# Routing of the second expert layer, moved into the attention stage

### What is the reference?

```python
x = x + 0.5 * ffn(layernorm(x))
x = x + attention(layernorm(x))       # 16 heads of 16, scores times a decay, softmax
x = x + 0.5 * ffn(layernorm(x))

def ffn(x):                           # 8 experts, 2 for each token
    top, idx = top_k(x @ router_w + router_b, k=2)
    gate = softmax(top)
    # tokens are sorted by expert; each expert's rows:
    y = (silu(rows @ we_gate[e]) * (rows @ we_up[e])) @ we_down[e]
    # each token's two rows, times their gates, are added up
```

### What was edited?

Attention gets a `route_order` for each unit of 256 tokens: eight kinds of plan items, one per step, which with the `sum` before them make nine stages. They normalise the unit's rows while they are still in `ob`, turn them, take the logits, pick the experts, rank the tokens and scatter the rows into `xs`. The tables that result (`P`, `EX`, `M`, `first`, `fin`) are held in a `Routes` object that the second layer reads. The second layer skips the routing loop; it loads and splits its weights through four staging places instead of two, and VectorE splits them behind the table of blocks. The first layer routes as before.

```diff
+    def route_order(self, b, t2):
+        for kind in ("r_stats", "r_newton", "r_center", "r_turn", "r_logits", "r_pick", "r_rank", "r_place"):
+            yield from (None, (kind, b, t2))
...
             if late:
-                yield from advance(late)
+                for item in advance(late):
+                    yield item
+                    if item[0] == "sum":
+                        route.append((item, self.route_order(*item[1:])))
+            yield from routing()
...
# tensor, attention
+            if kind == "r_turn":
...
+                w.wait_ge(*self.r_normed.at(u + 1))
+                for k in range(2):
+                    for t in range(2):
+                        ins = e.transpose(to[:, 256 * k + 128 * t:256 * k + 128 * t + 128], self.RX[:, u % 2, t, 128 * k:128 * k + 128], self.ident[:])
...
+            if kind == "r_logits":
+                w.wait_ge(*self.result("r_turn", *at))
+                w.wait_ge(*self.s_read.at(z - 2))
+                for t in range(2):
+                    for k in range(2):
+                        ins = e.matmul(bank[z % 3][:, E * t:E * t + E], self.rxT[:, k, 128 * t:128 * t + 128], self.rw[:, k, :], start=(k == 0), stop=(k == 1))
...
+            if kind == "r_rank":
...
+                w.wait_ge(*self.r_picked.at(4 * b + t2 + 1))
+                w.wait_ge(*self.s_read.at(z - 2))
+                e.matmul(of[:, 0:E], self.tri[:], self.O[:, 0, :], start=True, stop=True)
+                e.matmul(of[:, E:2 * E], self.tri[:], self.O[:, 1, :], start=True, stop=False)
+                e.matmul(of[:, E:2 * E], self.ones[:], self.O[:, 0, :], start=False, stop=True)
+                for t in range(2):
+                    ins = e.matmul(of[:, 2 * E:3 * E], self.ones[:], self.O[:, t, :], start=(t == 0), stop=(t == 1))
...
# scalar, attention: r_turn copies the turned rows to rxT, and
             if kind == "out":
...
+                w.wait_ge(*self.r_normed.at(4 * b + t2 - 1))
...
# vector, attention
+            if kind == "r_stats":
...
+                w.wait_ge(*self.summed.at(u + 1))
+                w.wait_ge(*self.r_normed.at(u))
+                for t in range(2):
+                    k = own.end(e.bn_stats(self.rst[:, t, :], self.ob[:, t2 % 2, 256 * t:256 * t + 256]))
...
+            if kind == "r_logits":
...
+                w.wait_ge(*self.r_picked.at(4 * b + t2))
+                k = own.end(e.tensor_tensor(self.lg[:], of, ..., ALU.add))
...
+                for t in range(2):
+                    k = own.end(e.max(self.m8[:, t, :], self.lg[:, t, :]))
...
+            if kind == "r_rank":
...
+                k = own.end(e.tensor_tensor(pr, ..., self.OH[:], ALU.mult))
+                w.wait_ge(*k)
+                e.tensor_reduce(self.routes.P[:, ...], pr, op=ALU.add, axis=AX.X).then_inc(self.s_read.sem, 1)
...
# gpsimd, attention
+            if kind == "r_newton":
...
+                w.wait_ge(*self.r_var.at(u + 1))
+                k = own.end(e.tensor_tensor(rs, ve, self.half[:, 0:2], ALU.pow))
...
+            if kind == "r_center":
...
+                w.wait_ge(*self.r_scattered[u % 2].at(64 * (u // 2)))
+                for t in range(2):
+                    ins = e.tensor_scalar(self.RX[:, u % 2, t, :], self.ob[:, t2 % 2, 256 * t:256 * t + 256], self.rmv[:, t, 0:1], self.rrs[:, t:t + 1], ALU.subtract, ALU.mult)
+                ins.then_inc(self.r_normed.sem, 1)
+            if kind == "r_pick":
...
+                w.wait_ge(*self.r_logits.at(u + 1))
+                if u:
+                    w.wait_ge(*self.s_taken("r_rank", (u - 1) // 4, (u - 1) % 4))
+                e.tensor_copy(self.routes.M[:, tt, :], self.m8[:, :, 0:2])
+                k = own.end(e.tensor_copy(self.routes.EX[:, tt, :], self.i8[:, :, 0:2]))
+                w.wait_ge(*k)
+                for t in range(2):
+                    for c in range(2):
+                        k = own.end(e.tensor_scalar(self.OH[:, t, c, :], self.misc[:, 0:E], self.routes.EX[:, 8 * b + 2 * t2 + t, c:c + 1], None, ALU.is_equal))
+                w.wait_ge(*k)
+                e.tensor_tensor(self.O[:], self.OH[:, :, 0, :], self.OH[:, :, 1, :], ALU.add).then_inc(self.r_picked.sem, 1)
+            if kind == "r_place":
...
+                w.wait_ge(*self.s_taken("r_rank", b, t2))
+                w.wait_ge(*self.r_scattered[u % 2].at(64 * (u // 2)))
...
+                for t in range(2):
+                    for c in range(2):
+                        e.indirect_dma_start(self.xs, bass.IndirectOffsetOnAxis(ap=self.idx[:, u % 2, t, c:c + 1], axis=0),
+                                             self.RX[:, u % 2, t, :], None).then_inc(self.r_scattered[u % 2].sem, 16)
...
# expert layer
         def weights(i):
-            w.wait_ge(*self.w_lo.at(i - 1))
-            e.dma_start(self.wst[:, i % 2], ...).then_inc(self.w_in[i % 2].sem, 16)
+            w.wait_ge(*self.w_lo.at(i - 3))
+            e.dma_start(self.wst[:, i % 4], ...).then_inc(self.w_in[i % 4].sem, 16)
+        if self.routed:
+            for i in range(24):
+                weights(i)
...
# expert layer, vector, behind the table of blocks
+        if self.routed:
+            for i in range(24):
+                self.split_weight(e, w, i)
```

More of the change, by code:

```diff
@@ L158, in __init__ @@
         ctx.close()
[L161 to L164, removed]
+        self.loaded = sig.new("m_loaded", 16 * (3 if self.routed else 8))
+        self.w_in = sig.ring("m_w_in", [16 * 6] * 4)
         self.padded = sig.new("m_padded", 16 * NR)
@@ L227, in weights @@
         def weights(i):
-            w.wait_ge(*self.w_lo.at(i - 1))
[L229 to L238, removed]
+            w.wait_ge(*self.w_lo.at(i - 3))
+            e.dma_start(self.wst[:, i % 4], self.shares[i][0].rearrange("(k p) n -> p k n", p=128)).then_inc(self.w_in[i % 4].sem, 16)
+        if self.routed:
+            for i in range(24):
+                weights(i)
+        else:
+            for dst, src in ((self.trif[:], self.cst["tri"]), (self.rw[:], self.wt["rw"].rearrange("(k p) n -> p k n", p=128)),
+                             (self.rb[:], self.wt["rb"].rearrange("(o n) -> o n", o=1).to_broadcast([128, E]))):
+                e.dma_start(dst, src).then_inc(self.loaded.sem, 16)
+            for g in range(XB):
+                load(g)
+            for g in range(NG + 4):
+                if g >= 5 and g + 3 < NG:
+                    load(g + 3)
+                if g == 5:
+                    weights(0)
+                if 5 <= g and g - 4 < 24:
+                    weights(g - 4)
         w.wait_ge(*self.pad_rows.at(1))
-        w.wait_ge(*self.consts.at(2))
+        w.wait_ge(*self.consts.at(1 if self.routed else 2))
         for x in range(self.NR):
@@ L246, in sync @@
         w.wait_ge(*self.w_hi.at(24))
[L247 to L250, removed]
+        if not self.routed:
+            w.wait_ge(*self.ranked.at(NG))
+            w.wait_ge(*self.xT_full.at(2 * NG))
+            for i in range(XB):
+                w.wait_ge(*self.scattered[i].at(128 * shares_of(NG, XB)[i]))
         w.wait_ge(*self.padded.at(16 * self.NR))
@@ L291, in tensor @@
         fence(w, self.begin)
-        w.wait_ge(*self.loaded.at(96))
-        for g in range(NG + 4):
+        w.wait_ge(*self.loaded.at(48 if self.routed else 96))
+        for g in range(0 if self.routed else NG + 4):
             if 0 <= (i := g - 2) < NG:
@@ L371, in scalar, with split_weight @@
         fence(w, self.begin)
-        for g in range(NG + 4):
+        def split_weight(i):
+            w.wait_ge(*self.w_in[i % 4].at(16 * (i // 4 + 1)))
+            e.activation(self.shares[i][1][0], self.wst[:, i % 4], ACT.Copy).then_inc(self.w_hi.sem, 1)
+        if self.routed:
+            for i in range(24):
+                split_weight(i)
+        for g in range(0 if self.routed else NG + 4):
             if 0 <= (i := g - 2) < NG:
@@ L388, in split_x @@
             e.activation(self.xgT[:, j % 3, 0], bank[j % 2][:, 0:256], ACT.Copy).then_inc(self.xg_hi.sem, 1)
-        for i in range(self.XB):
+        for i in range(0 if self.routed else self.XB):
             w.wait_ge(*self.scattered[i].at(128 * shares_of(NG, self.XB)[i]))
@@ L412, in vector @@
         region, iota8, iotap = self.misc[:, 0:NR], self.misc[:, 0:8], self.misc[:, 16:17]
-        base, first, fin = self.base, self.first, self.fin
+        first, fin = self.first, self.fin
         fence(w, self.begin)
-        w.wait_ge(*self.loaded.at(96))
-        e.tensor_copy(self.tri[:], self.trif[:])
-        e.memset(self.ones[:], 1.0).then_inc(self.consts.sem, 1)
         e.memset(self.zero[:], 0.0).then_inc(self.consts.sem, 1)
[L419 to L422, removed]
+        w.wait_ge(*self.loaded.at(48 if self.routed else 96))
+        if not self.routed:
+            base = self.base
+            e.tensor_copy(self.tri[:], self.trif[:])
+            e.memset(self.ones[:], 1.0).then_inc(self.consts.sem, 1)
```

(65 more changed lines are left out.)

181 lines of the change are left out of this document (134 added, 47 removed).

### Where does the old version spend its time?

The page is one execution under the profiler, slowest core; times in us unless marked ns, Lnnn a source line. Parts: engine busy times, 40 slices in busy tenths (PEclk is TensorE's granted clock), DMA queues, the critical chain, the costliest instruction groups (busy, mean ns, idle before and its releaser), DMA issues.

```text
span 6664.6 us, 112067 instructions
## 1 busy us (share of the span) xinstructions
PE 5572.3 (84%) x35596; PEld 3239.0 (49%) x35596; DVE 4381.9 (66%) x14029; ACT 3383.0 (51%) x4774; POOL 2957.3 (44%) x2325
## 2 busy tenths in 40 slices
PE   4459996489999999999999999999999643899771
PEld 4448885134444444444444444444444443788551
DVE  6555554277767777777777777777778455555453
ACT  1124442266666666666666666666676311444220
POOL 5630001555555555555556556556541366000445
PEclk9999998599999999999999999999999755999886
DMA  4423333333333333333333333333332243333555
GB/s 152 147 96 105 104 105 98 92 95 102 109 103 97 106 106 100 107 105 106 101 109 107 103 105 106 108 97 107 101 95 76 92 150 121 98 105 105 166 182 188
DMA packets 566701, 742.14 MB, mean 111 GB/s; under 512 B 98290, under 2 KB 482420, under 8 KB 566132
## 3 DMA queue, kind: packets, MB, share of 16 engines
q1 hardware_dynamic: 516980, 600.70, 30.7%
q0 software_dynamic: 49152, 134.28, 6.3%
HBM read 441.30 MB, written 293.34 MB: 110 GB/s over the span
## 4 chain that ended last, share of the span: by engine, by line
PE 58%; DVE 16%; POOL 9%; issue 9%; another core or an unknown queue 3%; ACT 3%; SPq 1%; DMA 1%; ACTq 0%; POOLq 0%; DVEq 0%
PE psum L1062 11%; PE psum L347 11%; PE psum L949 10%; PE psum L959 8%; PE psum L364 5%; DVE at_mx L1171 3%; POOL at_qs L1265 2%; PE psum L962 2%; POOL at_qs L1271 2%; DVE at_Sd L1166 2%; PE psum L336 2%; PE psum L355 2%; POOL at_pt L1271 2%; ACT at_pt L1100 1%
## 5 line engine op out<-in xcount | busy, mean ns | idle before, releaser
L1171 DVE TENSOR_REDUCE at_mx<-psum 128x4 f32<-128x512 f32 x3584 | 2226.8, 682 | 867.5 <-PE psum L949 859.3
L1125 ACT ACTIVATE at_P<-psum 128x1024 f32<-128x1024 f32 x2048 | 2036.4, 1022 | 661.0 <-PE psum L962 637.1
L949 PE MATMUL psum<-at_kst,at_qst 96*128 96x128 bf16 (+3 forms) x7168 | 1336.8, 293 | 135.7 <-DVE at_mx L1171 51.1
L959 PE MATMUL psum<-at_qst,at_kst 99*128 99x512 bf16 (+3 forms) x5120 | 1125.1, 317 | 62.8 <-ACT at_P L1125 61.9
L1062 PE MATMUL psum<-at_P,at_V 128*17 128x512 f32 x8192 | 1091.6, 605 | 0.0
L949 PEld LDWEIGHTS psum<-at_kst,at_qst 96*128 96x128 bf16 x7168 | 551.7, 98 | 1074.9 <-DVE at_mx L1171 505.1
L959 PEld LDWEIGHTS psum<-at_qst,at_kst 99*128 99x128 bf16 x5120 | 463.4, 98 | 339.8 <-ACT at_P L1125 89.4
L1277 POOL TENSOR_TENSOR at_Sd<-at_Sd,at_m 128x1024 f32<-128x1024 f32 x256 | 483.6, 1898 | 275.0 <-DVE at_m L1180 270.9
L630 POOL DMA_INDIRECT m2Y<-ys,m2yi x256 | 244.0, 953 | 745.8 <-DMA ys<-m2X 515.9
L962 PE MATMUL psum<-at_ident,at_Sd 128*128 128x128 f32 x2048 | 564.5, 276 | 0.0
L1166 DVE CUSTOM_DVE_ANT_0 at_Sd<-psum,at_Dm 128x128 f32<-128x128 f32 x2048 | 442.6, 286 | 113.0 <-PE psum L949 113.0
(11 more groups left out here) (246 smaller groups left out, 7970.4 us busy)
## 6 DMA issues: line engine op xcount, KB each, us to landing
parts<-at_pt SPq DMA_DIRECT2D x768, 128.0 KB
at_qst<-parts SPq DMA_DIRECT2D x1536, 64.0 KB
at_kst<-parts SPq DMA_DIRECT2D x256, 192.0 KB
m2X<-xs SPq DMA_DIRECT2D x272, 128.0 KB, 2.0
ys<-m2X SPq DMA_DIRECT2D x272, 128.0 KB
m1X<-xs SPq DMA_DIRECT2D x264, 128.0 KB, 2.1
ys<-m1X SPq DMA_DIRECT2D x264, 128.0 KB
at_kst<-parts SPq DMA_DIRECT2D x256, 128.0 KB
```

The lines of the kernel that those rows point to most:

```text
L949: ins = e.matmul(bank[(z + u) % 3][:, col - 512 * u:col - 512 * u + ln], self.qst[0:96, s, side, 128 * t:128 * t + 128], self.kst[0:96, s, ...
L959: e.matmul(slot[a % 2][:, q0:q0 + ln], self.kst[0:99, s, side, 128 * kb:128 * kb + 128], self.qst[0:99, s, 1 - side, q0:q0 + ln], start=Tr ...
L1125: e.activation(self.P[:, i % NP, :], slot[a % 2], ACT.Exp).then_inc(self.taken.sem, 1)
L1171: e.tensor_reduce(self.mx[:, p % 2, hh, 8 * o + 4 * u:8 * o + 4 * u + 4], of, op=ALU.max, axis=AX.X).then_inc(self.s_read.sem, 1)
```

### How long did it take before?

| | us |
|---|---|
| median of 3 runs | 6685.31 (6676.5 to 6696.01) |
| the profiled execution's own time | 6666.65 |
| its span | 6664.6 |
| TensorE (PE) busy in it | 5572.3 |
| VectorE (DVE) busy | 4381.9 |
| ScalarE (ACT) busy | 3383.0 |
| GpSimd (POOL) busy | 2957.3 |

### What did the forecast say?

It took the second expert layer's routing and attention, where TensorE is busy 59.2 of 60 us, to decide the time: 6685 - 316 saved in routing + 250 paid in attention = 6620 us, range 6480 to 6770.

### Did it help?

The kernel now needs 3.9% more time.

| | before | after |
|---|---|---|
| median, us | 6680.91 (6664.86 to 6696.01, 8 runs) | 6937.44 (6926.48 to 6952.23, 8 runs) |
| profiled execution, time and span, us | 6666.65, 6664.6 | 6930.39, 6928.5 |
| TensorE, VectorE, ScalarE, GpSimd busy, us | 5572.3, 4381.9, 3383.0, 2957.3 | 5632.4, 4335.1, 3387.3, 3328.4 |

The kernel became slower: ratio 1.0386, 95% interval 1.037 to 1.0402.

A forecast was written before the change was run, and what follows sets the result against it.

The forecast's parts named there:

- the other side: In attention, hand-overs to GpSimd stall TensorE 25 us a block, attention loses 400 us, 6770 us; slower had chance 0.28.
- the stretch of 428 us: Attention tail's end to first expert block fetch, without expert matmuls: estimated at 112 us after the change, 316 us saved.
- the tail: End of attention: the last 256 tokens go through nine dependent stages there, some 30 us.
- table, weights, padding and first fetches: Before the second layer's expert matmuls: block table about 22 us, weight loads some 33, padding stores and first fetches 25.
- attention pays 16 us a batch entry, 250 us: In attention, added routing work costs 16 us for each of 16 blocks, 250 us in sum.
- overflow: Attention's output-row stretch: 74 us of GpSimd work in 60; most of the 14 us too much becomes TensorE idle time.
- a unit costs GpSimd 9.3 us: In attention, four indirect DMAs, two centrings and about fifteen small operations add about 9.3 us per 256 tokens.
- TensorE's added 2.1 us a unit, 134 us: In attention, four transposes and nine small matmuls a unit, 134 us for 64 units, partly hidden in waits for GpSimd.

### Why was the prediction wrong?

The prediction said 6620 us, within 6480 to 6770, and gave faster a chance of 0.60; the kernel took 6937 us, 1.0386 times the time before (1.037 to 1.0402). It also named the other side, 6770 us; that had the right cause, the hand-overs to GpSimd, and too small a size, 25 us a batch entry.

**The main cause.** GpSimd's own time in attention. Attention lost 581.7 us, and the routing that left the second layer gave back 319.3. In one batch entry GpSimd is busy for 38.7 us more than before, and the batch entry takes 40.2 us longer. Every engine works through its plan in order, and GpSimd's new instructions stand in that order ahead of results for which TensorE and VectorE wait. The largest part is issuing the indirect scatters: one every 1.27 us, four a unit of 256 tokens, 20.3 us a batch entry. With these replaced by plain DMAs of another queue to fixed rows (not in the order of experts) the kernel fell by 304 us, from 1.0386 to 0.9931 of the time before; the issue of all 64 units' scatters is 325 us. With four arithmetic instructions of GpSimd, 4.84 us together, put at the place of those scatters, and no indirect DMA there, 243 of the 304 us came back (1.0295). Those two runs show that the time on GpSimd is the cost of the scatters, for four fifths of it. The remaining 61 us are not settled: the stand-ins are 17 us shorter in all, and waits of the next centring for the rows' DMA are nearly absent beside them (1.9 us in 3000 us of the trace, against 33.4), but no run told these apart from a cost of the scattered DMAs themselves.

The Trainium skill, "TensorE: Matmul & The Clock Gate", section "Architectural detail: the array is 16× 32×32, not 1× 128×128", says that the queues of ScalarE and VectorE are strictly first in, first out, and GpSimd's on each of its cores. The trace agrees: a centring that VectorE waits for started at 2751.00 us, behind 4.86 us of other centring that stands ahead of it in GpSimd's program, and VectorE stood for 4.42 us.

**Step: the stretch of 428 us shrinks to 112, 316 us saved. Right.** Measured between landmarks, from the last batch entry's first sum to the first expert fetch, 443.1 us became 123.8: 319.3 saved. Its parts moved against each other. From that sum to the landing of the last scatter it takes 60.5 us where the last load of before came 15.1 us after it, so the tail costs 45 us more and not 30; table, weights, padding and first fetches together take 63 us and not 80.

**Step: attention pays 16 us a batch entry, 250 us. This one failed: it paid 38.8 us, 581.7 us over 15 entries.** The term was built as an overflow: 74 us of GpSimd's work in a stretch of 60 us, 14 us too much, and only the overflow would become TensorE's idle time. GpSimd did not overflow. In the 60 us behind a first sum it is busy for 42.01 us; the routing of the four units spreads over 107 us, from the first sum at 2734.1 to the end of the last scatter at 2841.5. In the 120 us behind a first sum GpSimd is busy for 86.12 us and idle for 34, and TensorE all the same fell from 114.73 to 94.43 us busy. The work fitted and was paid, because others wait for what stands behind it in the order. Over the batch entry TensorE's idle time grew by 23.7 us and its busy time by 16.5. The full length of GpSimd's added work, some 46 us a batch entry as measured, would have been a better start than the overflow: 38.8 us of time were lost. The added matmuls make a part of these, 9.3 us of TensorE's busy time in a batch entry where the plain DMAs and deeper buffers have taken most stalls away, and the lower granted clock another, some 7 us.

**Step: a unit costs GpSimd 9.3 us. Too low.** It takes about 11.5 us: 1.8 for the reciprocal root, 2.4 for the two centrings, 1.9 for the picks, 5.4 for the placing. The scatter was taken at its busy time, 969 ns, without the 0.30 us between two issues: 1.2 us a unit. The rest of the difference is in the small operations and in the placing's cast and start.

**Step: TensorE's added 2.1 us a unit, 134 us, are partly hidden in its waits for GpSimd. Borne out for a second portion.** With that work done twice the time rose by 34 us. With the plain DMAs and deeper buffers, where TensorE waits less, the same doubling cost 98 us. What the first portion costs was not measured by itself.

**What the prediction left out: the buffers' depth.** One set of statistics and picks and two of the centred rows make VectorE wait for the centring of the unit before, 110.8 us of it in 3000 us. With all of them doubled the kernel gained 132 us (1.0188), and together with the plain DMAs 424 us (0.9752 of the time before), about the sum of the two. Even then attention takes 205 us more than before: in one batch entry 14.0 us, of which TensorE is busy for 9.3 and idle for 4.7.

**What stays open.** Moving the real scatters later, with deeper buffers, gave back only 98 us (35 steps later, where they fell among the gathers of the next batch entry) and 84 us (22 to 28 steps later, in a stretch where GpSimd idles), where plain DMAs in their stead gave 291. In the second, holes of about 10 us appeared in which VectorE and ScalarE waited for something unnamed, and TensorE for VectorE. So it is not shown that any place in this plan would make the scatters free, and a cost of the indirect DMAs that does not depend on the place is not excluded.

### What carries over to other kernels?

Work that is woven into another stage, on an engine that hands results to the others in program order, is priced at its full length until the plan shows what stands right behind it; a busy share of 48% is no room. An indirect DMA is priced by the distance between two issues and not by its busy time, and where it stands ahead of results that others wait for, most of that price is paid for the time alone: four plain instructions, 4.84 us in place of 5.1, cost four fifths as much. A wait that looks one unit back turns each such delay into a wait of the next engine: 132 us here, by a few doubled buffers.

The Trainium skill says for GpSimd, "Perfetto Trace Analysis", section "Optimizing GPSIMD Operations": "Prefer implementations on other engines where possible." The kernel with the placing taken to plain DMAs of SyncE's queue agrees, by 304 us, but it leaves out the order by experts.

### What did the runs show of the hardware that was not expected?

- Four indirect DMAs of 128 rows of 1 KB in a row hold GpSimd for 5.1 us, one every 1.27 us, with 0.30 us of issue between them; the landing of the very last one fills 2.40 us of the chain.
- Stalls of TensorE of 4 to 7 us, a few in each batch entry, came with a lower granted clock: 0.87 of the 2.4 GHz level on average in the 120 us of the routing, where it was 0.99 before. The transposes behind such a stall (L1114) took 350 ns each on average; those of the same form elsewhere (L1074) stayed at 278.
- With twelve scatters issued back to back, VectorE stood for about 10 us and ScalarE for most of that, released by something that the profile doesn't name, and TensorE waited for VectorE; VectorE's waits of this kind came to 93.9 us in 13 pieces, ahead of one line alone, against 7.1 us in the kernel after.
- Elementwise operations of GpSimd on 128x2 elements took 0.20 us each, and 0.72 us for the power: chains of them, one waiting for the other, made 1.8 us a unit.
